# A graph layer on one core: PE's turn reordered, and the filters' bias written by ACT

## The edit

PE's turn becomes: filters (both halves), job, sums, selection, first layer of pair s+2. DVE waits for the filters' own signal `fil_done` in place of `pe_turn`, which the first layer raises. From the third pair on, ACT copies the bias row into both filter banks of pair s+1 after its silu of pair s+2, and PE adds its products to what stands there.

```diff
+            def bias_ahead(s):
+                act.wait_ge(red_done, run(s, LAG))
+                n = tiles_in(s)
+                act.copy(fil_ps[s % 2][:, 0:n * F].rearrange("p (j f) -> p j f", f=F), rows[:, 0:1, :].to_broadcast([P, n, F])).then_inc(bias_set, 1)
...
                 if s + FILL < PAIRS:
                     silu_hid(s + FILL)
+                if 2 <= s + 1 < PAIRS:
+                    bias_ahead(s + 1)
...
                 one_hots(s)
-                dve.wait_ge(pe_turn, after(s))
+                dve.wait_ge(fil_done, s + 1)
...
             def filters(s, half):
                 to = fil_ps[s % 2][:, GC * half:GC * half + GC]
-                if half == 0:
-                    pe.wait_ge(red_done, run(s, LAG))
-                bias_of(to, 0, TPG)
+                if s < 2:
+                    bias_of(to, 0, TPG)
+                elif half == 0:
+                    pe.wait_ge(bias_set, s - 1)
                 if half == 0:
                     pe.wait_ge(hid_done, run(s))
                 for j in range(TPG):
                     at = slice(GC * half + j * P, GC * half + (j + 1) * P)
-                    i = pe.matmul(to[:, j * P:(j + 1) * P], hid[:, s % 2, at], w["fw2_s"][:, :], start=False, stop=j == TPG - 1)
+                    i = pe.matmul(to[:, j * P:(j + 1) * P], hid[:, s % 2, at], w["fw2_s"][:, :], start=False, stop=j == TPG - 1, skip_group_check=s >= 2)
...
                 i = filters(s, 0)
+                if tiles_in(s) == L:
+                    i = filters(s, 1)
+                i.then_inc(fil_done, 1)
                 if s in JOBS:
                     job(s)
-                if tiles_in(s) == L:
-                    i = filters(s, 1)
-                if s + FILL < PAIRS:
-                    hidden(s + FILL)
-                else:
-                    i.then_inc(pe_turn, 1)
                 for a in SUMS_AT.get(s, ()):
                     pair_sums(a)
                 if s in SEL_COUNT:
                     select(s)
+                if s + FILL < PAIRS:
+                    hidden(s + FILL)
```

More of the change, by code:

```diff
@@ L358, in gnn_layer @@
         e_gathered = [sem(f"e_gathered{r}") for r in range(EARLY_PAIRS)]
-        pe_turn, hid_done, oh_done, msg_done, masked, first_done, red_done, half_msg, half_first, half_masked, half_red, win_done, group_done = (
-            sem(n) for n in ("pe_turn", "hid_done", "oh_done", "msg_done", "masked", "first_done", "red_done", "half_msg",
+        pe_turn, fil_done, hid_done, oh_done, msg_done, masked, first_done, red_done, half_msg, half_first, half_masked, half_red, win_done, group_done = (
+            sem(n) for n in ("pe_turn", "fil_done", "hid_done", "oh_done", "msg_done", "masked", "first_done", "red_done", "half_msg",
                              "half_first", "half_masked", "half_red", "win_done", "group_done"))
-        n_relu, job_made, job_taken, n_rows, last_l1, last_mid, last_l2, last_row = (
-            sem(n) for n in ("n_relu", "job_made", "job_taken", "n_rows", "last_l1", "last_mid", "last_l2", "last_row"))
+        n_relu, job_made, bias_set, job_taken, n_rows, last_l1, last_mid, last_l2, last_row = (
+            sem(n) for n in ("n_relu", "job_made", "bias_set", "job_taken", "n_rows", "last_l1", "last_mid", "last_l2", "last_row"))
         s_resid, resid_back = sem("s_resid"), sem("resid_back")
```

## The program it belongs to

```python
h = maximum(layernorm(x), 0)
W = silu(edge_attr @ fw1 + fb1) @ fw2 + fb2      # filters, one row of 128 per edge
y = silu(h @ aw1 + ab1) @ aw2 + ab2              # node table
msg = W * y[src]
agg = segment_sum(msg, dst, 6250)
return x + h + silu(agg @ ow1 + ob1) @ ow2 + ob2
```

## Where the time went without the edit

| what | before |
|---|---|
| time, median of 3 runs | 2625.77 us (2620.27 to 2632.41) |
| profiled execution, its own time | 2623.56 us |
| span of the profile | 2621.7 us |
| PE busy | 1633.3 us (62%) |
| DVE busy | 1335.9 us (51%) |
| ACT busy | 345.6 us (13%) |
| GpSimd busy | 1458.1 us (56%) |
| mean granted TensorE clock | 0.757 of full |

### One profiled run, no edit

The page is one execution under the profiler, slowest core; times in us unless marked ns, Lnnn a source line. Parts: engine busy times, 40 slices in busy tenths (PEclk is TensorE's granted clock), DMA queues, the critical chain, the costliest instruction groups (busy, mean ns, idle before and its releaser), DMA issues.

```text
span 2621.7 us, 26123 instructions
## 1 busy us (share of the span) xinstructions
PE 1633.3 (62%) x7440; PEld 1013.8 (39%) x7573; DVE 1335.9 (51%) x2155; ACT 345.6 (13%) x418; POOL 1458.1 (56%) x1547
## 2 busy tenths in 40 slices
PE   3455765665566567676766766757566657476665
PEld 2243433333334334443443433434334334243343
DVE  5376444444445345555455553546445545455555
ACT  3222111111111111110111010011010011010111
POOL 5466555554554554556555655654556645556563
PEclk9665777777878787887787778768767767787777
DMA  4432221221212212222221222212222222222221
GB/s 137 150 96 73 62 69 49 65 59 62 66 57 62 66 58 61 66 74 73 67 71 50 67 74 67 71 54 66 70 62 64 76 63 63 64 69 70 63 78 41
DMA packets 84371, 181.97 MB, mean 69 GB/s; under 512 B 30400, under 2 KB 43840, under 8 KB 84224
## 3 DMA queue, kind: packets, MB, share of 16 engines
q0 software_dynamic: 49280, 101.02, 13.3%
q10 hardware_dynamic: 22368, 66.07, 7.6%
q1 hardware_dynamic: 12576, 13.17, 1.5%
HBM read 170.51 MB, written 9.63 MB: 69 GB/s over the span
## 4 chain that ended last, share of the span: by engine, by line
another core or an unknown queue 38%; PE 34%; issue 16%; DVE 7%; ACT 4%; DMA 0%; ACTq 0%; DVEq 0%; SPq 0%
PE banks L1188 10%; PE banks L1145 9%; PE banks L1132 8%; PE banks L1197 3%; DVE sums L877 3%; ACT hid L550 2%; PE banks L1077 2%; DVE banks L881 1%; DVE banks L874 1%; PE banks L1084 1%; ACT hs L624 1%; PE banks L1073 0%; PE banks L1062 0%; DVE stats L848 0%
## 5 line engine op out<-in xcount | busy, mean ns | idle before, releaser
L485 POOL DMA_INDIRECT xg<-node_table,src x1492 | 1411.3, 946 | 1096.4 <-DVE banks L874 654.1
L1145 PE MATMUL banks<-wts,hid 128*128 128x128 f32 x3224 | 535.6, 306 | 245.2 <-issue 242.5
L909 DVE TENSOR_SCALAR spare<-sel_marks 128x512 bf16<-128x512 bf16 x588 | 142.8, 301 | 999.2 <-remote 633.6
L1145 PEld LDWEIGHTS banks<-wts,hid 128*128 128x128 f32 x3224 | 510.3, 220 | 311.8 <-issue 277.3
L1188 PE MATMUL banks<-spare,parts 128*128 128x512 bf16 x1692 | 503.4, 442 | 112.7 <-issue 108.9
L1132 PE MATMUL banks<-attr,wts 50*128 50x512 f32 x806 | 309.5, 815 | 382.0 <-ACT mid L559 85.4
L877 DVE TENSOR_REDUCE sums<-banks 128x128 f32<-128x1024 f32 (+1 forms) x408 | 494.0, 1211 | 13.6
L550 ACT ACTIVATE hid<-banks,cols 128x1024 f32<-128x1024 f32 x202 | 224.6, 1112 | 1556.7 <-remote 1200.2
L1188 PEld LDWEIGHTS banks<-spare,parts 128*128 128x128 bf16 x1764 | 199.1, 115 | 366.4 <-issue 254.3
L874 DVE TENSOR_TENSOR banks<-banks,xg 128x1024 f32<-128x1024 f32 (+1 forms) x189 | 228.5, 1209 | 86.7 <-remote 75.2
L881 DVE TENSOR_TENSOR banks<-banks,other 128x1024 f32<-128x1024 f32 (+1 forms) x204 | 248.7, 1219 | 7.0
(11 more groups left out here) (111 smaller groups left out, 438.1 us busy)
## 6 DMA issues: line engine op xcount, KB each, us to landing
attr<-in_attr ACTq DMA_DIRECT2D x67, 768.0 KB
e_x<-node_table SPq DMA_DIRECT2D x2048, 0.5 KB
xg<-node_table,src POOLq DMA_INDIRECT x1492
row_first<-node_table SPq DMA_DIRECT2D x1024, 0.5 KB
hs<-node_table ACTq DMA_DIRECT2D x6, 512.0 KB
sel_src<-in_sel_src ACTq DMA_DIRECT2D x12, 256.0 KB
resid_s<-residual ACTq DMA_DIRECT2D x8, 256.0 KB
out<-res ACTq DMA_DIRECT2D x8, 256.0 KB
```

Source lines behind the costliest of these rows:

```text
L485: pool.indirect_dma_start(xg[:, i % XG, j, :], None, table[:, :], bass.IndirectOffsetOnAxis(ap=src[:, s * L + j:s * L + j + 1], axis=0))\
L909: last = dve.tensor_scalar(sel_hot[:, s % 2, i, :], sel_marks[:, k % 2, :], float(k // 2 + 1), None, ALU.is_equal)
L1145: i = pe.matmul(to[:, j * P:(j + 1) * P], hid[:, s % 2, at], w["fw2_s"][:, :], start=False, stop=j == TPG - 1)
```

## A guess before measuring

The prediction saw no engine full and hand-offs between PE, ACT and DVE as the bound. Its terms summed as 2626 - 55 - 90 + 90 = 2571 us; it predicted 2575 us, range 2440 to 2720 us.

## Timing with the edit

New time over old: 1.0806, so slower.

The changed kernel took 2844.85 us (median of 10 runs, 2821.71 to 2891.88), the kernel before 2625.15 us beside it (10 runs, 2620.27 to 2641.85). The ratio is 1.0806, with a 95% interval of 1.0766 to 1.0845: about 220 us slower.

A forecast was written before the change was run, and what follows sets the result against it.

The forecast's parts named there:

- What bounds the kernel: Whole kernel: no engine is full; it lives on hand-offs between PE, ACT and DVE; GpSimd's gathers are longest, 1411 us.
- the chain's unnamed releases: Chain of waits: 38% on releases the profile cannot name, mostly ahead of ACT's silu of the hidden layer, 1033 us.
- PE loses its bias products, 55 us: PE's turn: two bias products fewer on 200 turns, 168 us of PE time, worth about 55 us at PE's chain share.
- The message no longer waits for the first layer, 90 us: DVE's message: an earlier message frees a gather buffer earlier; GpSimd uses part of its 575 us wait, 90 us gained.
- The round trip costs a fifth of 440 us, 90 us: PE's next filters wait for ACT's silu and copy, 2.2 us a turn over 200 turns; a fifth reaches the end.
- The strongest way to slower, 2700 us: Trip PE, ACT, PE on the path every second turn, unnamed releases falling into it unhidden: 220 us, ending near 2700 us.

## Looking back

### Why the prediction was wrong

The forecast was 2575 us, 2440 to 2720 us, most likely faster; the time was 2844.85 us. The main cause of the loss: ACT copied the bias of the next pair only after its silu of the pair after it, and that silu waits for PE's first layer, which now closes the turn. When that layer ended over 6 us into a run of gathers, the silu began over 1 us late in 73 of 83 cases, a median 2.6 us after the run and up to 17.7 us after the layer's recorded end. So the copy came late, and PE could not make its next filters while the gathers ran. With those two ACT steps exchanged and all else kept, the kernel took 2578.54 us, a ratio of 0.9789 to before against 1.0806 with the change: the order of two ACT steps is worth 0.1017 x 2625 = 267 us.

- *What bounds the kernel.* The forecast had hand-offs between PE, ACT and DVE in charge and no engine full. This held. The gathers' busy time stayed (1411 and 1417 us), and GpSimd's wait for the message grew from 654.1 to 879.0 us, by 225 us, about the loss. One reading was wrong: the forecast put most of the chain's unnamed releases ahead of the silu, judging by the sum of ACT's waits there. Followed through the chain, 438 of these 998 us stood there before; in the changed kernel it is 982 of 1183 us.
- *PE loses its bias products, 55 us.* This step failed in size. PE's busy time did fall, but the new order with the bias still on PE took 2585.96 us (ratio 0.9819), and with the bias on ACT out of the way 2578.54 us (0.9789): 0.003, or 8 us, with intervals that overlap. Between these two PE's busy time fell by 41 us (1565.1 to 1524.2), where the forecast took off 168 us. PE's share of the chain was not a price for PE's instructions.
- *The message no longer waits for the first layer, 90 us.* Right in kind, and mis-sized: the new order and the earlier message, with the bias still on PE, gave 48 us (2633.88 to 2585.96 us); the two were not taken apart. There PE's idle time ahead of the first layer fell from 382.0 to 235.7 us, by 146 us, three times the gain.
- *The round trip costs a fifth of 440 us, 90 us.* This is the step that failed and turned the sign. The forecast named the trip, silu and copy in a row ahead of the next filters, but priced it by its length, 2.2 us a turn, and took it for hidden in most turns. It measured 267 us, and its length was not its price: 0.82 us more of ACT work in the trip added about 31 us over 200 turns, not clear of noise, where 164 us would follow if each turn paid. In the changed kernel 57 of GpSimd's standing times, 660 us in all, had filters that were not even begun when the gathers ended; before, 7 did, 106 us. The other standing times went from 548 to 219 us, which is why the net is 225 us. The forecast also left out what the wait does to PE: ahead of the filters of those 57, PE had stood idle a median 14.2 us, and in 34 of them the granted clock was at its 1.2 GHz level throughout, where a pair's filters took 3.78 us and not the 2.05 us of 2.4 GHz. Over all 57 the filters took 91 us more than at 2.05 us each, an estimate of the lower clock's part in the 660 us.
- *The strongest way to slower, 2700 us.* It named the right mechanism, that the releases which the profile cannot name fall into the trip with nothing left to hide them, and charged 220 us for a trip in every second turn, but as a side case. On top of the other terms, 267 us in place of 90 us would have given 2748 us; with all three terms as measured the sum is 2625 - 8 - 48 + 267 = 2836 us. These three are differences in a row from the kernel before to the changed one, so their sum shows how each term was mis-sized and is no test of its own.

With ACT's copy behind the silu but the old order of PE and DVE, the kernel took 2658.94 us (1.0094): there sums and selection run between the first layer and the next filters, and from 400 to 2500 us the weight loads of the filters waited 289.5 us for the copy, against 838.6 us with the whole change.

What stays open is why PE's signals are late in runs of gathers. Their lateness is in the traces of all seven kernels run; that the gathers cause it is not shown, as shorter or spaced runs of them were not tried.

### What to carry to other kernels

When work moves to another engine, ask which signal it now stands behind, not only how long it takes: let it wait for the signals that it needs and for no later one. The trace of before shows which signals come late and when; a hand-off that had a turn of slack there should keep it. Price a gain by the gap of the queue that sets the pace (here the gathers' wait for the message), not by an engine's share of the chain.

### What was not expected of the hardware

PE's signals came late when they fell into a run of gathers: of 83 first layers that ended over 6 us into a run, 73 had their silu start over 1 us late, with a median of 2.6 us after the last gather, and of 70 in the first 4 us none (changed kernel); the other six traces have 70 to 78 late of 73 to 87. ACT was not the late one: the semaphore update, where the trace has it, stands within 0.1 us ahead of the silu.

In five of the seven kernels some of PE's products slow down there as well. With the ACT steps exchanged, 73 of 544 selection products over 6 us into a run began over 1 us after the product before them, and none of 401 in the first 4 us; in the changed kernel none of 676 did over 6 us into a run. With the steps exchanged, ten microseconds into a run, they began some 1.4 us apart, and nine took 2.11 us early in the next run:

```profile
1267.08 0.38 PE L1196 MATMUL banks<-spare,parts 128*128 128x512 bf16 x1 [0.80 <-issue]
...
1268.49 0.38 PE L1196 MATMUL banks<-spare,parts 128*128 128x512 bf16 x1 [1.04 <-issue]
...
1269.91 0.38 PE L1196 MATMUL banks<-spare,parts 128*128 128x512 bf16 x1 [1.04 <-issue]
...
1286.30 2.11 PE L1196 MATMUL banks<-spare,parts 128*128 128x512 bf16 x9
```
